# Delta rule on 8 cores: TensorE's pair products and Gauss steps issued in halves, with other products between them

### What is the reference?

```python
q = l2norm(silu(conv(x @ Wq))) * SCALE      # 16 heads of 128
k = l2norm(silu(conv(x @ Wk)))
v = silu(conv(x @ Wv))
g_eff = -exp(A_log) * softplus(x @ Wf1 @ Wf2 + dt_bias)   # a decay for each 16 features
beta = sigmoid(x @ Wb)
def step(S, inp):                            # over 512 tokens
    S = S * exp(gt)[..., None]
    err = einsum('bhk,bhkv->bhv', kt, S)
    delta = bt[..., None] * (vt - err)
    S = S + kt[..., None] * delta[:, :, None, :]
    ot = einsum('bhk,bhkv->bhv', qt, S)
gate = x @ Wg + bg
y = o * silu(gate); y = y * rsqrt(mean(y * y) + EPS) * norm_w
return y @ Wo
```

### Which lines change?

The pair products of levels 0 to 4 are issued as two halves of two heads each, with one part of a gate product, a transpose of values or half of a projection between them. Between the two halves of a Gauss step stands half of the projection that used to follow both, or one of the far pair products. No instruction of another engine is moved.

```diff
-                def level(l):
-                    for b in range(SLOTS):
+                def half_level(l, h):
+                    for b in (2 * h, 2 * h + 1):
                         pairs(l, b)
...
                 gates(0, 0)
+                half_level(0, 0)
                 gates(0, 1)
-                level(0)
+                half_level(0, 1)
                 if grp:
                     y_turn(grp - 1, TPB - 1)
                 norm(grp, 4)
                 norm(grp, 5)
-                level(1)
+                half_level(1, 0)
+                gates(2, 0)
+                half_level(1, 1)
                 if grp:
                     y_out(grp - 1, TPB - 1)
                 norm(grp, 6)
                 norm(grp, 7)
-                gates(2, 0)
                 gates(2, 1)
-                level(2)
+                half_level(2, 0)
                 gates(3, 0)
+                half_level(2, 1)
                 gates(3, 1)
-                level(3)
-                for b in range(SLOTS):
-                    turn_values(b)
-                level(4)
+                turn_values(0)
+                half_level(3, 0)
+                turn_values(1)
+                half_level(3, 1)
+                turn_values(2)
+                turn_values(3)
+                half_level(4, 0)
                 if more:
                     pe.wait_ge(v_loaded, 16 * (grp + 2))
-                    project(0, grp + 1)
+                    project_part(0, grp + 1, 0)
+                half_level(4, 1)
+                if more:
+                    project_part(0, grp + 1, 1)
                 for l in range(SMALL):
                     eliminate(l, 0)
+                    if more and l < SLOTS - 1:
+                        project_part(l + 1, grp + 1, 0)
+                    elif l == SLOTS - 1:
+                        far_pairs(2 * (l - 2))
                     eliminate(l, 1)
                     if more and l < SLOTS - 1:
-                        project(l + 1, grp + 1)
+                        project_part(l + 1, grp + 1, 1)
                     if l == 0:
                         near_pairs(0)
                         near_pairs(1)
                     elif l == 1:
                         diagonal()
-                    elif l < SLOTS:
-                        far_pairs(2 * (l - 2))
+                    elif l == 2:
+                        far_pairs(0)
+                        far_pairs(1)
+                    elif l == SLOTS - 1:
                         far_pairs(2 * (l - 2) + 1)
```

### What does the profiler show before the change?

The page is one execution under the profiler, slowest core; times in us unless marked ns, Lnnn a source line. Parts: engine busy times, 40 slices in busy tenths (PEclk is TensorE's granted clock), DMA queues, the critical chain, the costliest instruction groups (busy, mean ns, idle before and its releaser), DMA issues. The chain is left out here.

```text
span 987.3 us, 22772 instructions; the slowest of 8 cores (961.9 to 987.3 us)
## 1 busy us (share of the span) xinstructions
PE 834.8 (85%) x9199; PEld 602.2 (61%) x9199; DVE 539.8 (55%) x1207; ACT 445.3 (45%) x1204; POOL 364.4 (37%) x328
## 2 busy tenths in 40 slices
PE   6567898969889688896968799559998999997998
PEld 4235666757567466674957556335565666666787
DVE  5866755679466676667614233368864333334211
ACT  4543564636556347463723322248862433333111
POOL 1549803598045962459702010466300000000122
PEclk9887888989799799999959789779998999997999
DMA  5267800088100761008190042167700044000560
GB/s 136 86 168 189 233 25 1 21 184 233 27 1 23 192 185 45 1 22 207 33 324 3 9 135 71 38 134 133 248 2 0 1 116 158 1 1 1 130 218 24
DMA packets 54599, 92.81 MB, mean 94 GB/s; under 512 B 7712, under 2 KB 24000, under 8 KB 54336
## 3 DMA queue, kind: packets, MB, share of 16 engines
q1 hardware_dynamic: 53840, 90.05, 33.8%
q0 software_dynamic: 384, 1.05, 0.3%
q10 hardware_dynamic: 272, 0.26, 0.1%
HBM read 85.42 MB, written 7.36 MB: 94 GB/s over the span
## 5 line engine op out<-in xcount | busy, mean ns | idle before, releaser
L713 POOL TENSOR_TENSOR KQ<-KT,dec 128x512 f32<-128x512 f32 x100 | 149.1, 1525 | 7.4 <-PE bankQ L1022 7.3
L1022 PE MATMUL bankP<-XT,W 128*128 128x512 f32 x192 | 107.3, 685 | 13.3 <-DVE VT L1397 7.8
L2186 POOL TENSOR_TENSOR e_sg<-e_sg,e_share 128x256 f32<-128x256 f32 x16 | 11.5, 725 | 207.0 <-DMA e_share_rem<-share 179.4
L887 ACT ACTIVATE R<-Rc 32x256 f32<-32x256 f32 x160 | 66.0, 412 | 29.8 <-DVE Rc L1564 27.8
L1022 PE MATMUL bankQ<-KQ 128*32 128x32 f32 (+2 forms) x2432 | 49.9, 214 | 29.9 <-issue 20.2
L769 POOL TENSOR_TENSOR yrs<-yms,mhalf 128x4 f32<-128x4 f32 x16 | 16.2, 1014 | 152.1 <-DVE yms L1418 152.1
L1022 PEld LDWEIGHTS bankQ<-KQ 128*32 128x32 f32 (+1 forms) x2432 | 44.2, 122 | 44.8 <-issue 31.2
L1022 PEld LDWEIGHTS bankP<-XT,W 128*128 128x128 f32 x192 | 36.4, 212 | 49.1 <-issue 28.3
L2831 ACT ACTIVATE c_s<-c_s,c_nmax 128x512 f32<-128x512 f32 x64 | 45.9, 717 | 24.1 <-DVE c_nmax L2909 24.1
L2126 PE MATMUL e_bank_up<-XT_hid,e_gu 128*128 128x256 f32 (+1 forms) x216 | 51.8, 398 | 2.1 <-DVE e_hT L2198 2.1
L2909 DVE CUSTOM_DVE_ANT_0 c_s<-c_bank_s,c_table 128x512 f32<-128x512 f32 x64 | 43.6, 685 | 9.5 <-PE c_bank_s L2743 8.0
(11 more groups left out here) (347 smaller groups left out, 2036.7 us busy)
## 6 DMA issues: line engine op xcount, KB each, us to landing
dec<-decay SPq DMA_DIRECT2D x128, 256.0 KB, 5.3
s_all<-in_L_ffn_all SPq DMA_DIRECT2D x9, 768.0 KB, 13.4
e_gu<-in_L_ffn_gate_up SPq DMA_DIRECT2D x9, 736.0 KB, 10.3
l_W<-in_L_ffn_kv_wT SPq DMA_DIRECT2D x8, 512.0 KB, 10.9
e_dn<-in_L_ffn_down SPq DMA_DIRECT2D x9, 384.0 KB, 10.0
W<-in_L_attn_Wv SPq DMA_DIRECT2D x4, 512.0 KB, 5.5
W<-in_L_attn_Wk SPq DMA_DIRECT2D x4, 512.0 KB, 7.9
W<-in_L_attn_Wq SPq DMA_DIRECT2D x4, 512.0 KB, 9.7
```

The lines of the kernel that those rows point to most:

```text
L713: last = nc.gpsimd.tensor_tensor(out[:, v], a[:, v], b[:, v], ALU.mult)
L887: last = nc.scalar.activation(Qd[near(j), eight(h), near(j)], Rc[near(j), eight(h), :], ACT.Copy)
L1022: return nc.tensor.matmul(out, lhsT, rhs, start=first, stop=last)
```

### How fast was the old version?

| what | before |
|---|---|
| median of 3 runs | 995.39 us |
| the profiled execution | 989.37 us |
| span of its slowest core (core 5) | 987.3 us |
| the eight cores' spans | 961.9 to 987.3 us |
| their mean granted TensorE clock | 0.908 to 0.933 |
| TensorE busy, matmul | 834.8 us (85%), 9199 instructions |
| TensorE busy, weight load | 602.2 us (61%) |
| VectorE busy | 539.8 us (55%) |
| ScalarE busy | 445.3 us (45%) |
| GpSimd busy | 364.4 us (37%) |

### What was expected?

It took each group's chain (GpSimd's key scaling, TensorE's pair products, VectorE, Gauss steps) as bounding, with TensorE's issue idle time winnable: 4.5 us from levels plus 2 us from Gauss steps, less 2 us, gives 991 us, between 982 and 999.

### Faster or slower?

Change in run time: -0.6%.

The changed kernel took 986.25 us (median of 14 runs, 980.62 to 1046.13) against 993.15 us before in the same session (14 runs, 984.99 to 1044.13). The ratio is 0.994, with a 95% interval of 0.9912 to 0.9968. Runs in which the cores of one die were held at a lower clock are in both ranges, but in none of the ratios and mean spans of this text. So the gain is some 3 to 6 us.

A forecast was written before the change was run, and what follows sets the result against it.

The forecast's parts named there:

- the sum: Whole kernel: 4.5 us off from halved levels, 2 us off from Gauss steps, 2 us against; 4.5 us off in all.
- later second halves: Second halves ready up to 1 us later behind a gate product, plus level 0's query wait: about 0.5 us a group, 2 us.
- the gaps marked "issue": TensorE's idle gaps in levels, bursts of tiny matmuls: read as outrunning instruction supply; bankQ lost 20.5 us, bankY 10.1 us.
- about half of 9 us of stalls before the pair products: Levels' pair products, four groups: issuing them in halves should avoid about half the stalls on the path, 4.5 us.
- The 9 us that the prediction put on the path: Levels: the second group's 3.2 of 7.2 us taken as the share on the path, applied to bankQ's 20.5 us.
- The Gauss steps' 2 us: Gauss steps: the change may give another 2 us there.
- The rival: Levels: supply limited over longer stretches, gaps only move, GpSimd key waits set the groups; 999.5 us; slower by over 0.3%: 0.17.

### Why was the prediction mostly right, and which step missed?

The main cause of the gain, as far as the runs show it: small matmuls in dense bursts use up TensorE's instructions faster than the instruction queue brings new ones, TensorE stands still ("issue": idle time in which it waits for nothing that the profile shows), and GpSimd, which waits for its buffers, and the granted clock suffer behind the longer stalls. Issuing the five levels of pair products in halves, with longer products between them, shortens these stalls. Over the delta rule, mean of eight cores, TensorE's idle time by issue fell from 38.7 to 30.5 us (29.0 us in a second profile), and stalls over 3.2 us from 3.2 to 1.1 per core. In the mean span of the eight cores over the timed runs, the levels halved alone gave 2.6 us (973.0 to 970.4 us, error 0.8 us), the Gauss steps halved alone 0.4 us (error 0.7 us), the whole change 4.4 us (error 1.0 us). Not shown is that the halves, and not the new order of the products around them, gave this time: the same order with whole levels took 1.5 us off (error 0.8 us). What the halves did beyond the order is seen in the clock, whose mean over the timed runs was 0.930 with the levels halved and 0.922 with the order alone (0.924 before, error of each 0.001 or less).

- **The time and its side.** Forecast was 991 us from 995.39 us, a gain of 0.44%. Measured was 0.6% in one session (986.25 against 993.15 us; 0.9912 to 0.9968) and 0.3% in another (0.9922 to 1.0016). The size was right within what the measurement can tell, and the range of 982 to 999 us held the median. But the terms behind it were not right one by one: the stretches with the levels gave 2.7 us and those with the Gauss steps 0.8 us, where the sum had 4.5 us and 2 us, less 2 us for later second halves. That the total fits is in part luck.
- **What the stalls are.** The prediction read the gaps marked "issue" as instruction supply that a burst outruns. That held: in 90 of 106 stalls over 1 us a 16 KB packet of the instruction queue landed inside the stall, and TensorE resumed a median of 1.45 us after a landing.
- **Where they would shrink: the step that missed.** The prediction said that the halves avoid about half of 9 us of stalls before the pair products, and that the Gauss steps give another 2 us. In front of bankQ, where the pair products go, stalls fell from 17.8 to 17.4 us only (16.2 us in the second profile): they became more and shorter (11 of up to 4.7 us to 14 of up to 3.2 us on core 5). What went was the stall that the bursts left to the next product: 3.9 us before the output product in the third group (its level stage shrank from 32.9 to 28.1 us), and 2.6 us before bankZ in the Gauss steps. A stall need not stand in the burst that causes it.
- **What the stalls cost: mis-sized.** The 9 us that the prediction put on the path were scaled up from one group of core 5. In the mean of the eight cores GpSimd waited 2.1 us behind late pair products before and 0.8 us after; the 7.3 us of core 5 (1.5 us after) were the most of any core. From the gate product ahead of level 0 to the first Gauss product GpSimd was busy for 124.5 of 127.8 us, the four groups together, and for 123.2 of 125.1 us after. So most of TensorE's stalls there lay beside GpSimd's work and can have cost little.
- **The Gauss steps' 2 us.** Their stalls fell in the first three groups from 8.0 to 4.6 us, but with the Gauss steps halved alone the mean span fell by 0.4 us. With them halved alone TensorE lost 5.0 us less to issue over the delta rule and waited 2.9 us longer for ScalarE's results (R from 5.2 to 7.2 us, Aqk from nothing to 0.9 us), so over half came back as waits for another engine.
- **What is given back.** The sum took 2 us for second halves that come later. TensorE's waits for the keys that GpSimd scales rose from 10.2 to 13.8 us, 3.6 us, and its waits for ScalarE by some 2.5 us. They are not a cost of later halves but the gain that another engine's pace does not let through: GpSimd's products of 1.5 us follow one another. In the kernel before with 32 tiny matmuls added, so that its instruction blocks fall elsewhere, issue fell by 9.5 us and the waits for keys rose by 8.6 us, and the ratio was 1.0009.
- **What was not in the sum.** The clock. In the third group's levels TensorE was granted 0.81 before and 0.97 after on core 5; the work behind the 5.09 us stall ran at 0.52. In the timed runs the mean clock was 0.923 to 0.924 before and 0.929 to 0.932 in all three kernels with halved levels, and 0.922 to 0.925 in the three others. A step of 0.0085, from 0.923 to 0.9315 with the whole change in the second session, is some 16 us less at the lower level in a span of 970 us (each such microsecond takes 0.5 from the mean of one microsecond). How much of it became time was not separated: the changed kernel with the 32 tiny matmuls added had 0.929 and a mean span only 1.2 us below the kernel before.
- **The rival.** "The gaps only move, and the kernel gets slower" was half right. With whole levels and only the neighbours moved, the long stall of the third group went in front of the moved gate product (3.7 us on core 5) and the clock of that stage stayed at 0.79, though the idle time by issue in all level stages fell from 23.1 to 19.6 us. With halves the gaps moved and shrank, to 19.0 us there.

Two things stay open. One is the part of the mere order, above. The other is how much is owed to where the instruction blocks happen to end. With the 32 tiny matmuls, half a block, added to both kernels, the change still has 5.2 us less issue than the kernel before (24.0 against 29.2 us), but its mean span was only 1.2 us below that of the kernel before without them (error 1.2 us), while the slowest core's ratio was 0.9952 (0.9907 to 0.9996).

### What carries over to other kernels?

Where a row says "issue" in or right behind a long run of tiny matmuls, look at the instruction queue: cut the run with products that take long for few instructions, and look at the clock behind a stall of several microseconds as well. Before such a change, see on all cores which engine is busy all through that stage, since what TensorE gains it may hand straight to a wait for that engine, as the kernel before with 32 tiny matmuls added did with 8.6 of 9.5 us. Adding half a block of harmless instructions is a cheap test of whether a result of half a per cent hangs on the placement of the code.

### What did the runs show of the hardware?

Adding 128 instructions of TensorE in an idle stretch, with nothing else changed, moved its idle time by "issue" from 38.7 to 29.2 us over the following 480 us, and took the third group's level stage (first pair product to first Gauss product) from 32.9 to 26.6 us. An instruction packet itself took 0.9 to 1.5 us in most cases on core 5, yet the stalls were up to 5.1 us, as a packet was started late: in the 5.09 us stall it started 2.6 us after TensorE stood still (about 322.35 to 324.93 us). What it waited for was not tried. The DMA engines were nearly full with other transfers until it started, a share of 0.93 (the column before the last):

```profile
322.35:324.93 2.58, 0.00 (x0) 0.00 (x0) 2.49 (x5) 0.00 (x0) 2.58 (x2) 1.00 0.93 213
```

That these transfers held it up is a guess that no run here tests.

In the stretches of the delta rule that hold neither levels nor Gauss steps, and in which the kernels do the same, the length went with the clock: 229.9 us with 45.1 us at the lower clock, 234.3 us with 55.7 us (two profiles of the changed kernel), 238.2 us with 62.0 us (the changed kernel with the 128 instructions added). So there some 0.4 to 0.5 us of time went with each microsecond at the lower clock.
